# Where the Winograd combinations of a ternary c_fc are made, and three smaller moves, in a fused FFN, attention, FFN kernel

**Profiler page.** How to read it: one execution, slowest core, us unless ns; L and a number is a source line. 1 busy time by engine, 2 the same in 40 slices (tenths; PEclk the granted TensorE clock), 3 DMA queues, 4 the chain that set the end, 5 groups by cost and what they waited for, 6 DMA issues and landing times.

```text
span 4866.3 us, 59581 instructions; the slowest of 8 cores (4843.9 to 4866.3 us)
## 1 busy us (share of the span) xinstructions
PE 4479.9 (92%) x20677; PEld 2033.3 (42%) x20780; DVE 2216.2 (46%) x2870; ACT 1752.2 (36%) x2081; POOL 309.3 (6%) x484
## 2 busy tenths in 40 slices
PE   0079999997999899999999999999999999999999
PEld 0034444443444344454444444444444444444444
DVE  1167764445778665312112110344334455655562
ACT  4544437756777222221121111113333343222220
POOL 0011111110000000000000000001111110000000
PEclk9999999999999999999999999999999999999999
DMA  9979989987888767811211121673333335667674
GB/s 297 316 248 307 298 264 298 320 274 221 255 258 242 262 211 242 284 54 62 77 70 70 70 89 51 175 213 130 119 124 115 129 144 198 222 230 255 218 259 154
DMA packets 287288, 951.89 MB, mean 196 GB/s; under 512 B 122000, under 2 KB 122128, under 8 KB 217360
## 3 DMA queue, kind: packets, MB, share of 16 engines
q1 hardware_dynamic: 237200, 750.91, 48.4%
q0 software_dynamic: 48640, 188.77, 10.9%
q10 hardware_dynamic: 1152, 8.39, 0.6%
HBM read 734.07 MB, written 188.74 MB: 190 GB/s over the span
## 4 chain that ended last, share of the span: by engine, by line
PE 85%; DMA 8%; DVE 2%; SPq 2%; ACT 2%; issue 2%; DVEq 0%; ACTq 0%; POOLq 0%; POOL 0%
PE ps L559 22%; PE ps L449 21%; PE ps L382 9%; PE ps L490 7%; PE ps L716 5%; PE ps L680 5%; PE ps L732 5%; PE ps L665 5%; PE ps L701 4%; DMA wp<-cfc 3%; PE ps L642 2%; DMA wp<-cpj 2%; SPq L1875 1%; DMA w<-w1d 1%; DMA x1d<-acc 1%
## 5 line engine op out<-in xcount | busy, mean ns | idle before, releaser
L449 PE MATMUL ps<-yTA,w 128*128 128x512 f16 x3072 | 683.9, 380 | 19.9 <-DMA w<-w1d 16.4
L559 PE MATMUL ps<-wu,aP 128*128 128x512 fp8e4 x3072 | 671.2, 379 | 0.0
L559 PE MATMUL ps<-wu,sS 128*128 128x512 fp8e4 x2304 | 517.6, 385 | 27.1 <-DMA wu<-w2d 9.9
L449 PE MATMUL ps<-tT,w 128*128 128x512 f16 x2304 | 514.9, 380 | 4.8 <-ACT sb L831 4.2
L490 PE MATMUL ps<-qs,aP 128*128 128x512 fp8e4 x2048 | 452.8, 384 | 33.4 <-ACT qs L801 32.2
L449 PEld LDWEIGHTS ps<-yTA,w 128*128 128x128 fp8e4 x3072 | 300.8, 98 | 387.0 <-issue 29.0
L382 PE MATMUL ps<-yTA,qs 128*128 128x512 f16 x2048 | 444.0, 380 | 12.1 <-ACT qs L770 12.1
L559 PEld LDWEIGHTS ps<-wu,aP 128*128 128x128 f16 x3072 | 300.6, 98 | 362.4
L1235 DVE TENSOR_TENSOR sb<-ps,sb 128x512 f32<-128x512 f32 x288 | 196.9, 688 | 494.5 <-PE ps L449 494.5
L878 ACT ACTIVATE zz<-zz 128x1024 f32<-128x1024 f32 x256 | 265.7, 1052 | 356.0 <-DVE zz L1389 298.2
L559 PEld LDWEIGHTS ps<-wu,sS 128*128 128x128 f16 x2304 | 227.8, 99 | 309.8 <-issue 46.9
(11 more groups left out here) (141 smaller groups left out, 4547.1 us busy)
## 6 DMA issues: line engine op xcount, KB each, us to landing
wu<-w2d SPq DMA_DIRECT2D x168, 1024.0 KB, 6.0
wp<-cfc SPq DMA_DIRECT2D x116, 1024.0 KB, 10.5
w<-w1d SPq DMA_DIRECT2D x48, 1792.0 KB, 8.7
wp<-cpj SPq DMA_DIRECT2D x64, 1024.0 KB, 14.4
wp<-cpj SPq DMA_DIRECT2D x128, 512.0 KB, 6.7
wst<-watt SPq DMA_DIRECT2D x64, 1024.0 KB, 5.0
uw_d<-us POOLq DMA_DIRECT2D x192, 256.0 KB, 6.1
vl<-uw_d SPq DMA_DIRECT2D x176, 256.0 KB, 6.0
```

Of the source, the lines that this page charges most:

```text
L449: ins = te.matmul(bank(b), slab[:, o:o + 128], moving(op, c), start=(fresh and c == 0), stop=(c == 7), skip_group_check=True)
L559: ins = te.matmul(bank(b), held(op, c, xy), wu[F.wulot(wi)][:, c * 512:(c + 1) * 512], start=(fresh and c == 0), stop=(c == 15), skip_grou ...
```

**Old kernel.**

- time, median of 3: 4872.73 us (4871.02 to 4877.04)
- the profiled execution: 4867.87 us, span of its slowest core 4866.3 us
- TensorE (PE) busy: 4479.9 us, 92% of the span
- VectorE (DVE) busy: 2216.2 us, 46%
- ScalarE (ACT) busy: 1752.2 us, 36%
- GpSimd (POOL) busy: 309.3 us, 6%, all but a little the issue of DMAs
- DMA: 951.89 MB, 196 GB/s
- spans of the 8 cores: 4843.9 to 4866.3 us, granted clock 0.991 or 0.992

**Computes.**

```python
def ternary_quantize(w):
    scale = jnp.maximum(jnp.mean(jnp.abs(w)), EPS)
    return scale * clip(round(w / scale), -1, 1)

def quantized_relu2(x):                       # 255 steps per row
    x = jnp.square(jax.nn.relu(x))
    xmax = jnp.maximum(jnp.max(x, axis=-1, keepdims=True), EPS)
    return round(x / xmax * 255) / 255 * xmax

def ffn(x, c_fc, c_proj):                     # D = 2048, H = 8192
    h = quantized_relu2(x @ ternary_quantize(c_fc))
    return h @ ternary_quantize(c_proj).T

x = x + 0.5 * ffn(layernorm(x), c_fc, c_proj)
x = x + attention_over_channels(layernorm(x), Wq, Wk, Wv, Wo)
x = x + 0.5 * ffn(layernorm(x), c_fc, c_proj) # the same weights
```

**Patch.**

- c_fc's combinations are no longer stored by A. Slabs come as 1 MB of signs in two DMAs, and at each use VectorE makes s1 and s2, GpSimd s3 and s4 (which overwrites a21). C does this for its first 16 pairs and stores the results; its last 16 pairs load whole slabs of 1.75 MB.
- Slabs have three buffers in place of two; the load of slab i waits for pair i-3 in place of i-2.
- The signs of a slab of c_fc are made in the order in which the plain product reads its four pieces (1, 2, 0, 3), and the product waits piece by piece.
- The residual x is no longer preloaded to `acc`. Its first quarter of products writes `acc`; x comes in 32 pieces of 256 KB, which VectorE adds during the second and third quarters.
- Of the four combinations of a pair of c_proj slabs, GpSimd makes one (b22-b12), VectorE three. Five pieces a pair in place of four of c_proj are rounded ahead in A's last two Winograd pairs.
- A's last normalisation is split between ScalarE and VectorE (two tiles each), and its second block of residual is issued by ScalarE's queue.

```diff
     def w1slot(self, i):
 
-        if self.first:
-            return 1 + i % 2
-        return 0 if i == 0 else 2 - i % 2
+        return (1, 0, 2)[i % 3] if self.first else i % 3
+
+    def w1raw(self, i):
+        return self.first or i < 16
 
     def w1count(self, i):
-        before = 0 if self.first or self.w1slot(i) == 0 else 128
-        return before + 16 * sum(self.w1slot(k) == self.w1slot(i) for k in range(i + 1))
+        before = 0 if self.first else (160, 192, 160)[self.w1slot(i)]
...
+ORD = (1, 2, 0, 3)
...
     def pe_mm1_slab(te, s):
-        te.wait_ge(s_sign, 4 * (s + 1))
         if s == 0:
...
+                    if jl % 2 == 0 and tb == 0 and dc % 8 == 0:
+                        te.wait_ge(s_sign, 4 * s + jl + dc // 8 + 1)
...
+                    if xy == 0 and F.w1raw(i):
+                        te.wait_ge(F.swd, 2 * i + 1)
...
+                    if xy == 0 and F.w1raw(i):
+                        te.wait_ge(F.swp, 2 * i + 1)
...
+                    if xy == 0 and F.w1raw(i):
+                        te.wait_ge(F.swp, 2 * i + 2)
...
     def act_sign(se, k, u):
 
         s = u // 4
-        se.wait_ge(s_r, u + 1)
-        if u % 4 == 0 and s >= 2:
+        done = 4 * s + ORD.index(u % 4) + 1
+        se.wait_ge(s_r, done)
+        if u % 4 == ORD[0] and s >= 2:
             se.wait_ge(A.mm1, 8 * (s - 1))
-            se.wait_ge(s_sq, 4 * (s - 1))
             se.wait_ge(s_qst[s % 2], 16 * (s // 2))
         i = se.activation(out=qs[s % 2][:, (u % 4) * 2048:(u % 4 + 1) * 2048], in_=piece(k)[:],
                           func=AF.Sign, bias=col(V_NMAGIC), scale=1.0, saturate=False)
         i.then_inc(s_sign, 1)
-        se.wait_ge(s_sign, u + 1)
+        se.wait_ge(s_sign, done)
         se.nop().then_inc(s_wfree, 1)
...
-                se.wait_ge(s_sq, 64)
-                for q in range(2):
-                    se.wait_ge(s_qst[q], 128)
-            if i2 == 1:
-                se.wait_ge(A.wust[3], 16 * 16)
+                se.wait_ge(A.wpe, 14 * 14)
             if i2 == 2:
                 se.wait_ge(s_wfree, 192)
             if i2 >= 3:
                 se.wait_ge(A.mm2, 8 * (i2 - 2))
-                se.wait_ge(s_tq, 4 * ((i2 - 3) // 2 + 1))
+                se.wait_ge(s_tq, 3 * ((i2 - 3) // 2 + 1))
+                se.wait_ge(s_t3, (i2 - 3) // 2 + 1)
                 se.wait_ge(s_q2st[i2 % 3], q2count(i2 - 3))
+        if i2 == 1 and k % 8 == 6:
+            se.wait_ge(A.wust[3], 16 * 16)
         se.activation(out=qs2[i2 % 3][:, (k % 8) * 1024:(k % 8 + 1) * 1024], in_=wp2[k % 3][:],
                       func=AF.Sign, bias=col(V_NMAGIC), scale=1.0,
                       saturate=False).then_inc(s_sign2, 1)
...
-        for q in range(4):
+        for q in range(2):
...
-                if first and s >= 14 and q >= 3:
+                if first and s >= 14 and q in (0, 3, 4, 5, 6):
...
-                    if i2 < 15:
+                    if k2 < 128:
...
+            if first and m == 3:
+                se.wait_ge(s_yn, 2)
+                se.wait_ge(s_yv, 2)
+                load_rx(se, A, x_h, 1, 0)
+                load_rx(se, A, x_h, 1, 1)
...
-    def dve_sq(ve, s, q):
-
-        a21, a11, a12, a22 = [qs[s % 2][:, i * 2048:(i + 1) * 2048] for i in range(4)]
-        sb = sq[s % 2 * 4:s % 2 * 4 + 4]
-        if q == 0:
-            ve.wait_ge(s_sign, 4 * (s + 1))
-            if s >= 2:
-                ve.wait_ge(s_sqst[s % 2], 64 * (s // 2))
-            x, y, op = a21, a22, OP.add
-        if q == 1:
-            ve.wait_ge(s_sq, 4 * s + 1)
-            x, y, op = sb[0][:], a11, OP.subtract
-        if q == 2:
-            x, y, op = a11, a21, OP.subtract
-        if q == 3:
-            ve.wait_ge(s_sq, 4 * s + 2)
-            x, y, op = a12, sb[1][:], OP.subtract
-        ve.tensor_tensor(out=sb[q][:], in0=x, in1=y, op=op, saturate=False).then_inc(s_sq, 1)
+    def dve_w1_s(ve, F, i):
+
+        slab = w1[F.w1slot(i)]
+        a11, a12, a22, s1, s2, s3, a21 = [slab[:, b * 2048:(b + 1) * 2048] for b in range(7)]
+        ve.wait_ge(F.w1ld[F.w1slot(i)], F.w1count(i))
+        ve.tensor_tensor(out=s1, in0=a21, in1=a22, op=OP.add, saturate=False).then_inc(F.swd, 1)
+        ve.wait_ge(F.swd, 2 * i + 1)
+        ve.tensor_tensor(out=s2, in0=s1, in1=a11, op=OP.subtract,
+                         saturate=False).then_inc(F.swd, 1)
 
     def dve_tq(ve, pr, q):
 
         s0, s1 = qs2[(2 * pr) % 3], qs2[(2 * pr + 1) % 3]
         b11, b21 = s0[:, 0:4096], s0[:, 4096:8192]
         b12, b22 = s1[:, 0:4096], s1[:, 4096:8192]
-        g = 4 * pr + q
-        slot = g % TQ
         if q == 0:
             ve.wait_ge(s_sign2, 8 * (2 * pr + 1) + 4)
             x, y = b12, b11
+            if pr:
+                ve.wait_ge(s_tst[0], 32 * pr)
         if q == 1:
             ve.wait_ge(s_sign2, 8 * (2 * pr + 2))
-            ve.wait_ge(s_tq, g)
-            x, y = b22, tq[(g - 1) % TQ][:]
+            ve.wait_ge(s_tq, 3 * pr + 1)
+            x, y = b22, tq[0][:]
         if q == 2:
-            ve.wait_ge(s_tq, g)
-            x, y = b21, tq[(g - 1) % TQ][:]
-        if q == 3:
-            x, y = b22, b12
-        if g >= TQ:
-            ve.wait_ge(s_tst[slot], 16 * (g // TQ))
-        else:
+            ve.wait_ge(s_tq, 3 * pr + 2)
+            x, y = b21, tq[1][:]
+        if pr == 0:
             ve.wait_ge(s_wfree, 192)
-        ve.tensor_tensor(out=tq[slot][:], in0=x, in1=y, op=OP.subtract, saturate=False).then_inc(s_tq, 1)
+        elif q:
+            ve.wait_ge(s_tst[q], 16 * pr)
+        ve.tensor_tensor(out=tq[q][:], in0=x, in1=y, op=OP.subtract, saturate=False).then_inc(s_tq, 1)
 
...
     def dve_ev2(ve, kp, dp, tc):
         n2 = (kp * 4 + dp) * 8 + tc
         ve.wait_ge(A.mm2, n2 + 1)
-        if kp == 0 and tc == 0:
-            ve.wait_ge(A.xacc[dp], 16)
-        if kp:
-            ve.wait_ge(A.ev2, n2 - 31)
         a = acc[:, tc * 2048 + dp * 512:tc * 2048 + (dp + 1) * 512]
+        if n2 == 0:
+            ve.wait_ge(A.wrl, 8 * 16)
+        if kp == 0:
+            ve.tensor_scalar(out=a, in0=bank(PLAIN2[n2 % NBANK]), scalar1=col(V_SC + tc),
+                             scalar2=None, op0=OP.mult).then_inc(A.ev2, 1)
+            return
+        ve.wait_ge(A.ev2, n2 - 31)
+        if kp == 2:
+            ve.wait_ge(A.xadd, n2 - 63)
         ve.scalar_tensor_tensor(out=a, in0=bank(PLAIN2[n2 % NBANK]), scalar=col(V_SC + tc),
                                 in1=a, op0=OP.mult, op1=OP.add).then_inc(A.ev2, 1)
         if kp == 3:
             ve.wait_ge(A.ev2, n2 + 1)
             ve.bn_stats(out=bst[:, tc * 24 + dp * 6:tc * 24 + dp * 6 + 6], in_=a)
+
+    def dve_xadd(ve, b):
+
+        dp, tc = b // 8, b % 8
+        a = acc[:, tc * 2048 + dp * 512:tc * 2048 + (dp + 1) * 512]
+        ve.wait_ge(A.xl[b % 2], 16 * (b // 2 + 1))
+        ve.wait_ge(A.ev2, 33 + b)
+        ve.tensor_tensor(out=a, in0=a, in1=xq[b % 2][:], op=OP.add).then_inc(A.xadd, 1)
 
...
+    def dve_norm1(ve, half):
+        ve.wait_ge(s_lc, half + 3)
+        ve.wait_ge(A.vpe, 4 if half == 0 else 14 * 7 + 10)
+        for q in (2, 3):
+            c = LATE + half * 4 + q
+            ve.tensor_scalar(out=ynat(8 + half * 4 + q), in0=acw[:, q * 2048:(q + 1) * 2048],
+                             scalar1=col(V_RS + c), scalar2=col(V_NB + c), op0=OP.mult,
+                             op1=OP.add).then_inc(s_yv, 1)
...
-                        u = (s + 1) * 4 + t // 2
+                        u = (s + 1) * 4 + ORD[t // 2]
                         dve_round_w(ve, 64 + u, u)
-                    if t % 2 == 1:
-                        dve_sq(ve, s, t // 2)
+                    if s == 15 and t == 1:
+                        dve_w1_s(ve, F, 0)
...
+                    if q == 0 and n < 15:
+                        dve_w1_s(ve, F, n + 1)
...
+                if first and q == 0 and s < 15:
+                    dve_w1_s(ve, F, s + 1)
...
-                    if i2 % 2 and tc in (1, 3, 5) and i2 < 15:
-                        dve_tq(ve, i2 // 2, (tc + 1) // 2)
-                    if i2 == 15 and tc < 3:
-                        dve_tq(ve, i2 // 2, tc + 1)
-                    if i2 == 15 and tc == 5:
+                    if i2 % 2 and tc in ((1, 4) if i2 < 15 else (0, 1)):
+                        dve_tq(ve, i2 // 2, 1 if tc < 2 and (tc == 0 or i2 < 15) else 2)
+                    if i2 == 15 and tc == 4:
                         dve_s(ve, F, 0, 0)
                     dve_ev2(ve, kp, dp, tc)
+                    if 32 <= step < 96 and step % 2 == 0:
+                        dve_xadd(ve, (step - 32) // 2)
                     if i2 == 15:
                         if tc == 3:
...
+            if t == 13:
+                dve_w1_s(ve, Cc, 0)
...
-            for k, op in enumerate((1, 2, 6, 4)):
-                g = 2 * (i2 - 1) + k
-                gp.wait_ge(s_tq, g + 1)
-                gp.dma_start(out=to[op][:, c:c + 4096],
-                             in_=tq[g % TQ][:]).then_inc(s_tst[g % TQ], 16)
```

(182 more changed lines are left out.)

23 lines of the change are left out of this document (9 added, 14 removed).

**After the run.** About level: a run takes 0.28% more time than it did.

The changed kernel takes 4890 us (median of six executions, 4878.2 to 4891.0 us) against 4873 us before: a ratio of 1.0028 between the means (4887.3 and 4873.4 us), 95% interval 1.0017 to 1.0038. The profiled execution took 4878.23 us, against 4867.87 us.

The account below looks back on a forecast made before the run. TensorE was taken to bound every stage after the first 261.8 us, so only its waits and lowered clock could shrink: -24, -8, -14, -6, -3 and +7 us sum to -48, giving 4825 us, range 4802 to 4856.

Parts of the forecast that it names:

- what is added lies off the path as long as GpSimd keeps pace: Winograd pairs and plain second product: the added VectorE and GpSimd work would not delay TensorE if GpSimd kept up.
- +7 us for new waits: Allowance for the first pair after each stage change, and for signs held until GpSimd has read a slab: +7 us.
- the 9 us that had been reckoned: GpSimd's estimated need at twice VectorE's time: 9 us of a 25 us Winograd pair, 9 us per two plain-second-product slabs.
- strongest way to the other side: GpSimd several times slower than VectorE, or slowing it; signs and pairs wait at 8 and 32 uses: 4890 us; slower 0.04.
- -24 us of waits: Start of plain second product: TensorE's 32.2 us wait for signs of c_proj falls to 8 us.
- -8 us of clock: Same stretch of the plain second product: granted clock 0.91 made 113.2 us of products about 10 us too long; -8 us.
- -14 us: First Winograd stage: six waits for a 1.75 MB slab, 16.4 us, go with third buffer and 1 MB loads.
- TensorE's wait before the first product: Start of the first product: beginning after one piece of signs instead of four saves 6 of 12.1 us.
- the split normalisation: Normalisation: half goes to VectorE, saving 3 of 7.3 us.

**Why the prediction was wrong.**

The forecast was 4825 us, 48 us faster. The kernel came out 0.28% slower, about 14 us.

**The main cause.** GpSimd's eight combinations in the plain second product (one a pair of c_proj slabs, 7.5 to 8.3 us each) stop VectorE for nearly their whole duration. Given back to VectorE alone, with all the rest of the change kept, that stage falls from 499.3 to 474.8 us and the kernel goes from 1.0028 to 0.9968 times the time before. Put on GpSimd in the kernel before, with nothing else changed, they raise the stage from 480.9 to 515.0 us and the kernel to 1.0071 times. The two runs show it from both sides. The combinations are why the kernel is slower, but not all of the miss: of 62 us between forecast and result they are about 29. The other 33 are two gains that were forecast and did not come, told below; without the eight combinations the change is worth about 16 us, not 48.

**The step that failed** is "what is added lies off the path as long as GpSimd keeps pace", with the +7 us for new waits that followed from it. GpSimd did keep pace: 7.5 to 8.3 us for the large combination and mostly 3.8 us for each small one, under the 9 us that had been reckoned, and no engine waited for a result of it. What was left out is that its time is also VectorE's. In the changed kernel's plain second product, against the run with only those eight moved back, VectorE's products for `zz` (its multiplication between the two products) rose from 58.4 to 65.9 us, its combinations from 70.6 to 77.7, its roundings from 44.0 to 61.5 and its adds of the residual from 21.8 to 41.6: 51.9 us in all, to spare 35.3, beside 63.2 us of GpSimd's work. The allowance of 7 us looked at queues between engines, and had no term for two engines that exclude each other. The Trainium skill, in "SBUF — State Buffer", section "Who interferes with whom", states the rule: VectorE and GpSimd share a pair of ports under an exclusive lock held for a whole instruction, which VectorE needs for two inputs in SBUF (against a GpSimd instruction that reads SBUF) and for its two-port modes. The traces agree: a 1.22 us multiplication with two SBUF inputs took 8.78 us beside a GpSimd instruction of 7.47 us, the fp32 to fp16 rounding (0.68 us alone) reached 7.99 us, and additions that read PSUM stayed at 746 ns. The scenario named as the strongest way to the other side was that GpSimd is several times slower than VectorE, or slows it, so that ScalarE's signs wait, at 4890 us. Its second half is what happened, with a chance of 0.04; that the measured median is also 4890 us is luck, since no sum stood behind that number.

**How a stopped VectorE reaches TensorE.** ScalarE's program squares `zz` ahead of the next pieces of c_proj, so when VectorE holds `zz` ScalarE holds the signs: it stood 8.44 us in the first case seen. With the combination on GpSimd in the kernel before, ScalarE's waits for this `zz` rose from 42.0 to 94.1 us and TensorE's waits for signs from 32.2 to 61.3. In the changed kernel the way is less plain. Against the run with the eight moved back, ScalarE's waits for `zz` rose from 14.5 to 34.9 us and those for loads of c_proj from 78.2 to 89.9; SyncE, which issues these loads behind the residual's, waited 66.2 us in place of 52.0 for VectorE's adds. How the loss divides between the two ways no run shows. The residual's adds make it worse, since they too have two SBUF inputs (1.30 us in place of 0.68 on average): without them the changed stage took 484.4 us. Without GpSimd's arithmetic they cost 3 us (469.9 against 466.7). So most of what they cost they cost together with the lock.

**The forecast for that stage was too large even so.** -24 us of waits and -8 us of clock were expected, from moving the residual away from the start and from ten pieces of c_proj rounded ahead in place of eight. With only the eight combinations given back the stage gained 6 us, not 32, and with the residual preloaded as well and all combinations on VectorE, 14. The start did as told: with the eight given back TensorE was busy 129.8 of the stage's first 130 us, where it had been 112.6. But the waits came back later: its idle time in the whole stage fell only from 27.2 to 22.8 us, where the forecast left 8 of 32.2 us of waits. That is the step that failed here: it priced a wait at the start as if nothing would wait behind it. Moving the residual cleared the start (114.6 us busy of 130 with the preload, 130.0 with the pieces, both with all combinations on VectorE) and won nothing over the stage (466.7 against 469.9 us). What sets the later waits was not taken apart; ScalarE's waits for loads of c_proj, 41.1 us between 1100 and 1640 us in the kernel before, were 72 to 90 us there in the changed kernel and in each of its variants but that with the pieces issued later.

**The first Winograd stage.** -14 us was expected from waits for slabs; the stage did not move (412.3 us both, and 406.9 us in one more trace of the old program, so no gain is hidden there). The slab waits (9.9 to 16.4 us by core before) did go, but 13.4 us of waits for VectorE's additions came in their place. VectorE now works there on combinations that it had made beside the plain first product; no run separates this from the other changes to the stage. Its waits for TensorE in this stage, a measure of its slack, fell from 116.1 to 37.1 us. The lock is not the reason alone: with all combinations on VectorE 9.4 us of those waits remained, and the stage took 409.7 us.

**Right:** TensorE's wait before the first product (7.1 us shorter, forecast 6) and the split normalisation (3.2 us, forecast 3). The last FFN took 4.1 us more, but that is no cost of the change: with the eight combinations of c_proj given back, its program is that of the changed kernel, and it took 1783.7 us against 1783.4 before. With its two small combinations on VectorE it took 1795.8 us, so there GpSimd is the better place for them, although VectorE's own are stretched in that stage too (6.44 us at the median for one of 2.28).

**What to carry to other kernels.**

Work moved from VectorE to GpSimd is free only where VectorE has the time to stand still: count GpSimd's duration as VectorE's too, here 7.5 to 8.3 us of standing for 4.4 us spared, unless VectorE meanwhile reads PSUM, as the additions that kept their 746 ns. Before moving work to an idle engine, look in the trace for what the loaded one does in the same microseconds, and for who is waiting behind it in program order. A wait taken away at the start of a stage is a gain only as far as the supply behind it keeps up: here 17 us of it came to 6 over the stage. And work taken off a stage in which the engine had slack (the combinations beside the first product) and put into one where TensorE waits on it every few microseconds saved no time here, though the kernel's traffic fell from 952 to 927 MB.

**What the runs showed of the hardware that was not expected.**

- GpSimd's subtraction of fp8 tiles took 3.83 us for 128x2048 and 7.47 us for 128x4096 at its fastest, VectorE's 2.28 and 4.41 us: 1.7 times as long. The Trainium skill, in "GPSIMD Engine Reference", section "3.1 Elementwise — side-by-side cycle accounting", has 1.96 for an fp32 add of 2048 elements, which no run here repeats.
- The lock works both ways: GpSimd's small combination took up to 5.93 us, and its large one up to 8.34 us. Who started first by the records does not tell who is held: begun 0.44 us ahead of GpSimd's, VectorE's combination of c_fc took 6.44 us; begun 0.05 us ahead, it took 2.29 and GpSimd's 5.93 us.
- A held instruction shows in the profile as a long busy one, not as idle time: VectorE's combination of c_fc is 2.28 us at its fastest and 6.44 at the median, and with eight of its instructions (35.3 us) moved to GpSimd in the kernel before, VectorE's busy time rose from 2216.2 to 2235.9 us.
- Waits cost more than their own time, since the granted clock falls with them: in the changed kernel's worst stretch (1350 to 1450 us) TensorE was busy 86.7 us of 100 and its granted clock was 0.93, where before it was busy 98.9 us at 1.00. Over the stage 13.0 us more of idle time went with 5.4 us more of busy time.
- Issuing the residual's 32 pieces four steps later, with the same bytes and work, raised the stage from 499.3 to 558.7 us: VectorE then stood 99.7 us for the pieces, each in its program ahead of work that ScalarE and TensorE needed.
